# A macaron block's five engine programs put in another order of single instructions, with other prologue slots and a full-height matmul

### What does this kernel compute?

```python
# 32 sequences of 512 tokens, D = 256, inner width 704
def fp4_quant_dequant(x):                     # blocks of 16 along the last dim
    scale = jnp.maximum(jnp.max(jnp.abs(xb), axis=-1, keepdims=True) / 6.0, 1e-12)
    idx = jnp.searchsorted(_MID, jnp.abs(xb / scale))
    return (_GRID[idx] * jnp.sign(xb / scale) * scale).reshape(shape)
def fp4_linear(x, w):
    return einsum('bsk,nk->bsn', fp4_quant_dequant(x), fp4_quant_dequant(w))
def ffn(x):
    return fp4_linear(silu(fp4_linear(x, w_gate)) * fp4_linear(x, w_up), w_down)
def attn(x):
    q, k = x @ Wq.T + bq, x @ Wk.T + bk
    p = softmax(q @ k.T / 16) + eye
    return (p - mean(p, axis=-1)) @ x
x = x + 0.5 * ffn(layernorm(x))
x = x + attn(layernorm(x))
x = x + 0.5 * ffn(layernorm(x))
```

### Which lines change?

The order of the instructions in all five `emit` functions is another one, and with it the ages: TensorE starts a tile's gate and up products at age 0 in place of 1 and multiplies down at age 3 in place of 5, VectorE forms the hidden tile at age 3 and adds the down product at age 6, where it was 1 and 5. The three gate/up parts of a tile now stand in one slot. The five first slots are emitted between the weight steps by four tables, one per engine. There is one more iteration, and the loop covers iterations 4 to 29 in place of 3 to 30. The last down matmul of the low weights, which took 64 rows, takes all 128. Of VectorE and TensorE only each condition and the first line of its instruction in the new order are shown; ScalarE, GpSimd and SyncE are laid out anew in the same manner.

```diff
@@ -58,18 +58,18 @@
 SP = 2.0 ** 14
 SLOTS = 8
-FIRST_IT, LAST_IT = -1, SEQS + 2
-LOOP_FROM, LOOP_TO = 3, SEQS - 1
+FIRST_IT, LAST_IT = -1, SEQS + 3
+LOOP_FROM, LOOP_TO = 4, SEQS - 2
 PAIRS = (LOOP_TO - LOOP_FROM) // 2
-A_TURNS = (("q1", "afront", 5), ("sum", "afront", 6), ("q0", "afront", 4))
-OUT_TURNS = (("down", "tile", 5), ("att0", "query", 6), ("att1", "query", 7))
-AGES = 8
+A_TURNS = (("sum", "afront", 5), ("q1", "afront", 4), ("q0", "afront", 3))
+OUT_TURNS = (("att1", "query", 6), ("att0", "query", 5), ("down", "tile", 3))
+AGES = 9
...
@@ -113,12 +115,17 @@
+            if j == 0 and 1 <= it + 1 < SEQS:
+                start(s, "load")
+            if j == 0 and 0 <= it - 3 < SEQS:
+                start(s, "store")
...
@@ -408,9 +415,10 @@
-        POOL_FRONT = {1: (0, 1, 2), 4: (3,)}
-        DVE_FRONT = {1: (0,), 4: (1, 2, 3)}
-        ACT_FRONT = {7: (1, 2, 3)}
+        POOL_EARLY = {1: (0,), 3: (1, 2), 4: (3, 4)}
+        DVE_EARLY = {0: (0, 1), 1: (2,), 2: (3,), 6: (4,)}
+        ACT_EARLY = {3: (0,), 7: (1, 2, 3), 11: (4,)}
+        PE_EARLY = {8: (0, 1), 14: (2,), 15: (3, 4)}
...
@@ -955,174 +973,184 @@
...
                 if s.front[4] is not None:
+                    v.tensor_reduce(f_am[:, :], blocks(f_xn[:, :], XB), AX.X, ALU.max,
+                if s.tile[3] is not None:
+                    v.scalar_tensor_tensor(out=hid[:, n % 2, :], in0=gu_ps[:, FF:GU], scalar=gu_unit[:, :], in1=sg[:, n % 2,
+                if s.tile[6] is not None:
+                    v.scalar_tensor_tensor(out=dst[:, seq % 2, t, :], in0=out_bank(turn_down[n]), scalar=h_sigma[:,
+                if s.front[4] is not None:
+                    v.tensor_scalar(f_s[:, :], f_am[:, :], 1.0 / 6.0, SMALL, ALU.mult, ALU.max).then_inc(f_s_done.sem, 1)
+                if s.front[5] is not None:
+                    v.scalar_tensor_tensor(out=f_q[:, :], in0=f_y[:, :], scalar=ROUND_MIN, in1=f_t[:, :], op0=ALU.max,
+                if s.tile[3] is not None:
+                    v.tensor_reduce(h_am[:, n % 2, 0:FB], blocks(hid[:, n % 2, :], FB), AX.X, ALU.max,
+                if s.query[6] is not None:
+                    v.reciprocal(s_rsum[:, :], s_sum[:, :]).then_inc(rsum_done.sem, 1)
+                if s.front[5] is not None:
+                    v.tensor_tensor(pairs(f_dq[:, 1, :]), pairs(f_q[:, :]), per_pair(f_sl[:, :, :], XB),
+                    v.tensor_tensor(pairs(f_dq[:, 0, :]), pairs(f_q[:, :]), per_pair(f_sh[:, :, :], XB),
+                if s.front[4] is not None:
+                    v.reciprocal(f_rs[:, :], f_s[:, :]).then_inc(f_rs_done.sem, 1)
+                if s.query[8] is not None:
                     v.scalar_tensor_tensor(out=x2[:, seq % 2, t, :], in0=out_bank(turn_att1[a]), scalar=1.0 / (SP * SX),
+                if s.tile[4] is not None:
+                    v.scalar_tensor_tensor(out=h_sl[:, n % 2, :, :], in0=twice(h_s[:, n % 2, 0:FB], FB), scalar=h_unit[:,
+                if s.query[5] is not None:
+                    v.tensor_reduce(s_nmax[:, :], sc_ps[:, :, :], AX.X, ALU.max, negate=True).then_inc(nmax_done.sem, 1)
+                if s.tile[4] is not None:
+                    v.scalar_tensor_tensor(out=h_t[:, n % 2, :], in0=h_y[:, n % 2, :], scalar=ROUND_MIN, in1=h_xq[:, n % 2, :],
+                if s.tile[3] is not None:
+                    v.tensor_reduce(h_am[:, n % 2, FB:FB + 1], h_am[:, n % 2, 0:FB], AX.X, ALU.max).then_inc(hm_done.sem, 1)
+                if s.query[5] is not None:
+                    v.scalar_tensor_tensor(out=s_mneg[:, :], in0=s_nmax[:, :], scalar=score_unit[:, :], in1=rho[:,
+                if s.afront[6] is not None:
+                    v.tensor_tensor(qT_lo[:, 0, :], qT[:, 0, :], qT_hi[:, 0, :], ALU.subtract).then_inc(ql_done.sem, 1)
+                if s.front[4] is not None:
+                    v.scalar_tensor_tensor(out=f_sl[:, :, :], in0=twice(f_s[:, :], XB), scalar=-SX, in1=f_sh[:, :, :],
+                if s.query[6] is not None:
+                    v.scalar_tensor_tensor(out=p16[:, 0, 1, :], in0=sc_ps[:, 0, :], scalar=s_scale[:, 0:1], in1=p16[:, 0, 0,
+                if s.tile[4] is not None:
+                    v.scalar_tensor_tensor(out=h_q[:, n % 2, :], in0=h_y[:, n % 2, :], scalar=ROUND_MIN, in1=h_t[:, n % 2, :],
+                if s.afront[6] is not None:
                     v.tensor_tensor(qT_lo[:, 1, :], qT[:, 1, :], qT_hi[:, 1, :], ALU.subtract).then_inc(ql_done.sem, 1)
+                if s.tile[3] is not None:
+                    v.tensor_scalar(h_s[:, n % 2, :], h_am[:, n % 2, :], 1.0 / 6.0, SMALL, ALU.mult,
                 if s.query[5] is not None:
+                    v.tensor_tensor(s_bias[:, :], s_mneg[:, :], rho[:, 2 * half:2 * half + 2], ALU.add).then_inc(bias_done.sem,
+                if s.query[6] is not None:
+                    v.scalar_tensor_tensor(out=p16[:, 1, 1, :], in0=sc_ps[:, 1, :], scalar=s_scale[:, 1:2], in1=p16[:, 1, 0,
+                if s.query[7] is not None:
+                    v.scalar_tensor_tensor(out=x2[:, seq % 2, t, :], in0=out_bank(turn_att0[a]), scalar=1.0 / (SP * SX),
+                if s.tile[4] is not None:
+                    v.tensor_tensor(pairs(h_dq[:, n % 2, 0:FF]), pairs(h_q[:, n % 2, :]), per_pair(h_sh[:, n % 2, :, :], FB),
+                if s.front[4] is not None:
+                    v.scalar_tensor_tensor(out=f_t[:, :], in0=f_y[:, :], scalar=ROUND_MIN, in1=f_xq[:, :], op0=ALU.max,
+                if s.tile[3] is not None:
                     v.reciprocal(h_rs[:, n % 2, :], h_s[:, n % 2, :]).then_inc(rs_done.sem, 1)
+                if s.tile[4] is not None:
+                    v.tensor_tensor(pairs(h_dq[:, n % 2, FF:2 * FF]), pairs(h_q[:, n % 2, :]), per_pair(h_sl[:, n % 2, :, :],
...
@@ -1233,87 +1264,88 @@
...
-                if s.query[4] is not None:
+                if s.query[6] is not None:
+                    attend(a, 1, turn_att1[a]).then_inc(out_full.sem, 1)
+                if s.query[3] is not None:
                     scores(half, 1).then_inc(score_full.sem, 1)
-                if s.tile[2] is not None:
-                    gate_up(n, 2).then_inc(gu_full.sem, 1)
                 if s.afront[5] is not None:
+                    add_tokens().then_inc(a_full.sem, 1)
+                if s.tile[0] is not None:
+                    gate_up(n, 0).then_inc(gu_full.sem, 1)
+                if s.afront[4] is not None:
                     project(tr_a, 1).then_inc(a_full.sem, 1)
-                if s.tile[5] is not None:
-                    terms += [(hT[:, n % 2, FULL, :], wd_hi[:, FULL, :]), (hT[0:REST, n % 2, FULL, :], wd_lo[0:REST, FULL, :])]
-                if s.query[6] is not None:
+                if s.query[5] is not None:
                     attend(a, 0, turn_att0[a]).then_inc(out_full.sem, 1)
-                if s.query[7] is not None:
-                    attend(a, 1, turn_att1[a]).then_inc(out_full.sem, 1)
-                if s.afront[6] is not None:
-                    add_tokens().then_inc(a_full.sem, 1)
-                if s.tile[1] is not None:
-                    gate_up(n, 0).then_inc(gu_full.sem, 1)
+                if s.tile[0] is not None:
                     gate_up(n, 1).then_inc(gu_full.sem, 1)
-                if s.afront[5] is not None:
+                    gate_up(n, 2).then_inc(gu_full.sem, 1)
+                if s.afront[3] is not None:
-                        ins = products(sc_ps[:, 0, t:t + 1],
+                        ins = products(sc_ps[:, 0, t:t + 1], [(aT[:, 0, t, e, :], aT[:, 1, t, e, :], m_hi[:,
-                if s.query[3] is not None:
+                if s.tile[3] is not None:
+                    terms += [(hT[:, n % 2, FULL, :], wd_hi[:, FULL, :]), (hT[:, n % 2, FULL, :], wd_lo[:, FULL, :])]
+                if s.afront[3] is not None:
+                    project(tr_a, 0).then_inc(a_full.sem, 1)
+                if s.query[2] is not None:
                     scores(half, 0).then_inc(score_full.sem, 1)
-                if s.afront[4] is not None:
-                    project(tr_a, 0).then_inc(a_full.sem, 1)
...
@@ -1350,16 +1382,17 @@
-            for k in range(TILES):
-                emit(first_front[k], None)
-            emit(first_slot, None)
+            for k in PE_EARLY.get(GU_TURNS - 1, ()):
+                emit(early[k], None)
+                for k in PE_EARLY.get(u, ()):
+                    emit(early[k], None)

```

More of the change, by code:

```diff
@@ L83, in __init__ @@
         self.afront = [None] * AGES
+        self.load = [None] * AGES
+        self.store = [None] * AGES
 def schedule():
     slots = []
-    count = dict(tile=0, query=0, front=0, afront=0)
+    count = dict(tile=0, query=0, front=0, afront=0, load=1, store=0)
     info = {"tile": [], "front": []}
@@ L435, in w_bank @@
             return ap if to is None or len(to.shape) == 2 else ap.rearrange("p (c o) -> p c o", o=P)
-        first_front = {s.j - TILES: s for s in slots if s.it < 0 and s.j >= TILES}
-        first_slot = [s for s in slots if (s.it, s.j) == (0, 0)][0]
```

(185 more changed lines are left out.)

754 lines of the change are left out of this document (299 added, 455 removed).

### What did one profiled run look like?

How to read it: one execution, slowest core, us unless ns; L and a number is a source line. 1 busy time by engine, 2 the same in 40 slices (tenths; PEclk the granted TensorE clock), 3 DMA queues, 4 the chain that set the end, 5 groups by cost and what they waited for, 6 DMA issues and landing times.

```text
span 2372.8 us, 45698 instructions
## 1 busy us (share of the span) xinstructions
PE 2049.9 (86%) x12746; PEld 1184.7 (50%) x12746; DVE 2135.3 (90%) x3961; ACT 1752.3 (74%) x4475; POOL 831.4 (35%) x759
## 2 busy tenths in 40 slices
PE   2578998989899898989989899998999988899976
PEld 1244555555555455555555555555555545555543
DVE  5668999999899999989999999998989989999965
ACT  2477887877788787778778777877777877787752
POOL 3233333343233334324334333433433333343321
PEclk6799999999999999999999999999999999999987
DMA  1234444455454445445445444454545444454532
GB/s 55 52 74 80 97 88 99 94 98 102 91 97 87 100 92 99 96 90 99 91 90 100 93 96 96 86 104 83 105 89 98 95 87 98 88 103 97 90 68 61
DMA packets 741595, 214.23 MB, mean 90 GB/s; under 512 B 706464, under 2 KB 741152, under 8 KB 741408
## 3 DMA queue, kind: packets, MB, share of 16 engines
q1 hardware_dynamic: 741408, 212.54, 45.2%
HBM read 19.53 MB, written 16.78 MB: 15 GB/s over the span
## 4 chain that ended last, share of the span: by engine, by line
issue 60%; POOL 15%; DVE 10%; ACT 10%; PE 3%; DMA 1%; POOLq 1%; DVEq 0%; ACTq 0%; SPq 0%
POOL tile_area L612 6%; POOL x_later L618 3%; POOL f_rstd L589 2%; POOL a_rstd L564 1%; ACT a_xs L755 1%; DVE tile_area L1009 1%; ACT xs_hi L793 1%; ACT a_xs L774 1%; PE out_ps L1259 1%; PE gu_ps L1205 1%; DVE f_t L1018 1%; DVE tile_area L1111 1%; ACT L908 1%; ACT L762 1%; ACT f_xn L785 1%
## 5 line engine op out<-in xcount | busy, mean ns | idle before, releaser
L1205 PE MATMUL gu_ps<-wgu_hi,xT 128*128 128x512 f16 (+1 forms) x3072 | 929.4, 364 | 87.1 <-ACT tile_area L908 41.6
L612 POOL TENSOR_TENSOR tile_area<-tile_area,h_rs 128x704 f32<-128x704 f32 x256 | 381.9, 1492 | 1229.9 <-DVE h_rs L1060 1229.9
L1205 PE MATMUL gu_ps<-wgu_lo,xT 128*128 128x512 f16 (+1 forms) x1536 | 559.2, 364 | 0.0
L1205 PEld LDWEIGHTS gu_ps<-wgu_hi,xT 128*128 128x128 f16 x3072 | 302.5, 98 | 423.4 <-ACT tile_area L908 52.5
L1259 PE MATMUL out_ps<-wd_hi,hT 128*128 128x256 f16 x1536 | 370.2, 283 | 86.8 <-DMA hT<-h_dq 45.0
L1259 PE MATMUL out_ps<-wd_lo,hT 128*128 128x256 f16 (+1 forms) x1536 | 384.4, 284 | 0.0
L1111 DVE SCALAR_TENSOR_TENSOR tile_area<-gu_ps,gu_unit,tile_area 128x704 f32<-128x704 f32 x256 | 237.6, 928 | 53.9 <-PE gu_ps L1205 28.6
L717 ACT ACTIVATE h_y<-tile_area 128x704 bf16<-128x704 f32 x256 | 200.9, 785 | 79.5 <-POOL tile_area L612 78.1
L908 ACT ACTIVATE tile_area<-gu_ps,gu_unit 128x704 f32<-128x704 f32 x256 | 213.6, 834 | 50.8 <-PE gu_ps L1205 50.3
L1124 DVE TENSOR_REDUCE h_am<-tile_area 128x44 f32<-128x704 f32 x256 | 226.3, 884 | 6.7
L1009 DVE SCALAR_TENSOR_TENSOR tile_area<-h_y,tile_area 128x704 f32<-128x704 bf16 x256 | 226.7, 885 | 2.8 <-ACT h_y L717 2.5
(11 more groups left out here) (170 smaller groups left out, 4007.2 us busy)
## 6 DMA issues: line engine op xcount, KB each, us to landing
x<-in_L_attn_x SPq DMA_DIRECT2D x32, 512.0 KB, 4.0
out<-x_later SPq DMA_DIRECT2D x32, 512.0 KB, 3.6
hT<-h_dq SPq DMA_TRANSPOSE x256, 3.6
pT<-p SPq DMA_TRANSPOSE x128, 3.1
xT<-f_dq SPq DMA_TRANSPOSE x64, 4.3
w_raw<-in_L_ffn_w_down SPq DMA_DIRECT2D x1, 704.0 KB, 7.5
w_raw<-in_L_ffn_w_gate SPq DMA_DIRECT2D x1, 640.0 KB, 4.6
w_raw<-in_L_ffn_w_up SPq DMA_DIRECT2D x1, 640.0 KB, 5.7
```

Of the source, the lines that this page charges most:

```text
L612: g.tensor_tensor(blocks(h_xq[:, n % 2, :], FB), blocks(hid[:, n % 2, :], FB), per_block(h_rs[:, n % 2, 0:FB], FB), ALU.mult).then_inc(xq_ ...
L1205: ins = t_.matmul(dst, x, y, start=(i == 0), stop=(i == len(todo) - 1))
```

### How long did it take before?

| | |
|---|---|
| time, median of 3 runs | 2367.03 us |
| span of the profiled execution (not among the 3 timed runs) | 2372.8 us |
| instructions | 45698 |
| VectorE busy | 2135.3 us, 90% |
| TensorE matmul busy | 2049.9 us, 86% |
| ScalarE busy | 1752.3 us, 74% |
| GpSimd busy | 831.4 us, 35% |

### Faster or slower?

Slower: a run takes 0.85% more time than it did.

The change made the kernel slower: 2391.68 us, the median of 4 runs (2388.07 to 2392.42), against 2368.85 us, the median of 4 runs before. The ratio is 1.0085, 95% interval 1.0063 to 1.0107; the two medians alone give 1.0096. The spans of the profiled executions differ by 13.4 us (2386.2 against 2372.8), less than the 22.8 us between the medians: the one after is the fastest of its four runs (2388.07 us), and the one before has a span that is longer than three of the four times.

The account below looks back on a forecast made before the run. VectorE was taken to bound the steady part, leaving only idle time to win. From 2367 us, 14 off the steady part, 10 off the prologue and 2 added for collisions gave 2345 us, range 2295 to 2395.

Parts of the forecast that it names:

- VectorE bounds the steady part, and the change takes no work from it, so only its idle time can be won.: Steady part: VectorE busy 378.7 of 400 us, so only its 5.3% idle time there, and prologue and drain, can be won.
- 2 us for new collisions.: Whole kernel: an allowance of 2 us added to the forecast time for new collisions in the new order.
- The wait of the score maximum goes; 14 us of the steady part.: Steady part: the score maximum's wait for TensorE, 23.1 us in 1600, and small gaps; about 25 us winnable, 14 counted.
- The loop's turn stays.: Head of each loop pass: the wait ahead of f_dq, 11 times at 3.0 us in 1600, stays, less one pass.
- 10 us off the prologue.: First 190 us, VectorE busy 115: front work between weight steps and TensorE's tiles two slots earlier win 10 us.
- The full-height matmul costs nothing.: Last down matmul of the low weights: 128 rows cost no more than 64, 283 against 288 ns.
- The way to the slower side that was named,: Handover of silu and hidden tile to TensorE: 0.2 us missed in each of 256 tiles adds 51 us, about 2395 us.

### Why was the prediction wrong?

Forecast were 2345 us, 1% faster; measured were 2391.68 us, 0.85% slower. The time lies inside the stated range of 2295 to 2395 us, but on the other side.

**The main cause.** The new order puts VectorE steps with two inputs in SBUF beside GpSimd's long operations, and they stand still until these end. They are h_sl (the low part of a hidden tile's scales), qT_lo (that of the attention queries) and h_t (a rounding step of the hidden tile). By such standing still VectorE's steps are stretched by 188 us in all after the change, and by 94 us before it. With nothing but two small steps moved up in the new program, the scales of a front and their reciprocals (f_s and f_rs), GpSimd's long scaling of the front (f_xq) runs beside the hidden tile's product, the down add and the block maxima h_am, and the kernel took 2302.87 us. That is 88.8 us less than the changed kernel and 2.9% less than the one before (ratio 0.9711). VectorE's busy time fell by 83.7 us in that run and its idle time changed by 0.9 us. So the new order without the collision with f_xq is a gain.

The Trainium skill states this under "SBUF — State Buffer", section "Who interferes with whom": a VectorE instruction with two SBUF inputs contends with a GpSimd instruction that reads SBUF, whoever issues first keeps the shared ports for the whole instruction, and the other blocks. The traces agree: h_sl, 0.30 us alone, took 1.92 us and ended 0.11 us after the f_xq that it stood beside. The same section says that a tensor_reduce never contends; h_am took 884 ns before and 875 ns after, and 0.89 us beside f_xq.

**"VectorE bounds the steady part, and the change takes no work from it, so only its idle time can be won."** The first half held in the new program: with f_s and f_rs moved up the time fell by 88.8 us where VectorE's busy time fell by 83.7. In the old program it held in part: with the low product of a tile (h_dq from h_q and h_sl) put right behind the reciprocal h_rs, busy time fell by 87.7 us and the time by 30. "Only its idle time can be won" is the step that failed. It took VectorE's busy time for the same 3961 instructions as fixed, and the busy time is what moved, by 42.6 us upward. It can move down as well: with f_s and f_rs up it is 41.1 us below that of the kernel before at the same stretch of about 94 us, 31.5 of them because records overlap more. A hint stood in the trace before: two products of the same shape and type, h_dq with h_sh and h_dq with h_sl, took 530 and 833 ns. 96 of the 213 us of the second were standing still.

**"2 us for new collisions."** This term of the sum was mis-sized. More collisions cost about 188 - 94 = 94 us of stretch. Busy time rose by only 42.6 us: 32.4 us went to records that overlap more, and the other records are about 20 us shorter in all.

**"The wait of the score maximum goes; 14 us of the steady part."** This step held: that wait, 23.1 us before, left the list, and short gaps between steps that hang on one another fell from 22 to 1.5 us in the 1600 us from 400 to 2000. New waits for a step of ScalarE (h_y, ahead of the rounding h_t), 45.5 us, took most of it back, so that 15.3 us of idle time were won there against the 14 forecast. Over the whole span it was 29.2 us, more than the 24 us counted for steady part and prologue together.

**"The loop's turn stays."** It shrank, from 3.0 us a pass (33.2 us in 11) to 1.7 us (20.0 in 12), with another step at the head of the program. Why it is shorter wasn't tried.

**"10 us off the prologue."** Only in part. The hid step of the first tile starts at 80.2 us (before 77.8) and of the thirty-third at 381.9 us (before 385.5): 3.6 us won, of 10. From there to the 225th tile the new order loses 12.9 us, and in the drain 4.1 us.

**"The full-height matmul costs nothing."** Right: 278 ns mean for the merged group of 1536 after, against 288 ns for the 64-row one before. That is no gain of the height: the products with the high weights, full height in both, went from 283 to 278 ns too.

**The way to the slower side that was named,** silu and hid handed over just too late for TensorE, was not it. TensorE waits more for both after (52.1 + 25.6 against 32.6 + 14.4 us in 1600), but with f_s and f_rs up the sum is still 65.9 us, and that kernel is faster than the one before. That the forecast range reached 2395 us and so took in the measured time came from this other mechanism: it was luck.

What stays open: the traces show 13.4 of the 22.8 us between the medians, as they come from a fast execution after and a slower one before. What makes up the idle time that came back when a stretch was taken away elsewhere is shown only in part.

### What carries over to other kernels?

Ahead of a new order, list VectorE's steps by where they read from, and put the ones with a PSUM operand, a single input or a reduction beside GpSimd's long operations; a step with two SBUF inputs there adds the rest of the GpSimd operation to its own length. Such standing still counts as busy, so compare the mean time of equal shapes, line by line, and not only waits. Less stretch is not yet less time: in the kernel before, moving one product so that it never met GpSimd freed 87.7 us of VectorE and brought 30 us, as the hidden tile's product then waited 60.3 us in 1600 for ScalarE's silu instead of 3.3; in the new program, with f_s and f_rs up, moving a GpSimd add by one slot, and the score maximum ahead of h_sl, cost 22.6 us though the stretch under the add fell from 41 to 4 us.

### What did the runs show of the hardware?

- Blocking shows in the duration of the blocked instruction: qT_lo took 682 ns alone and 2.31 us beside f_xq.
- It works in both directions. With a VectorE step of two SBUF inputs running, GpSimd stood still: f_xq took 2.64 us when it started with h_t (at 1025.19 us, 0.04 us after it), against 1.93 us alone, and f_rstd, a step of four columns, took 1.78 us against 1.02.
- The order of start decides. The low h_dq right behind h_rs, whose end releases GpSimd's h_xq, took 462 ns in the mean and about that in every tile; with an attention add of 0.36 us between them it took 1.65 us.
- A matmul of 64 rows takes no less time than one of 128: 288 against 283 ns.
